# A two-softmax attention layer: the distance product moves to VectorE, layer norm 1 to VectorE and ScalarE, and the input and concat splits are shared out anew

## The chip, the cores and the metric

The kernel runs on one core of a Trainium2 chip. The metric is the device time in microseconds (us) of one execution. TensorE (PE) multiplies, VectorE (DVE) and ScalarE (ACT) work on vectors, GpSimd (POOL) is a fourth vector engine that sees SBUF alone, SyncE (SP) issues the DMAs.

## The reference, cut to what matters

The layer takes `x` and `ctx` of 16 x 256 x 512 (batch, rows, features), 16 heads of 32 features.

```
q, k = proj(x, Wk, bk), proj(ctx, Wk, bk);  v = proj(ctx, Wv, bv)
scores  = q k^T / sqrt(32);  allow = lower triangle
s       = softmax(where(allow, scores, -1e32)) * allow
dist    = sqrt(clip((sum(s) - cumsum(s)) * |i - j|, 0))
effect  = clip(exp(-softplus(gamma_head) * dist), 1e-5, 1e5)
attn    = softmax(where(allow, scores * effect, -1e32))
x1      = layer_norm(x + (attn v) Wo^T + bo, ln1_w, ln1_b)
out     = layer_norm(x1 + relu(x1 W1^T + b1) W2^T + b2, ln2_w, ln2_b)
```

## The kernel before, in words

Every fp32 product of size is made of three passes of fp32r: each operand is split into a high part (a cast to fp32r) and a low part (the value minus its high part), and PE adds hi*hi, hi*lo and lo*hi (`three_passes`, L228 to L230). The first part of the program is attention for batch after batch, to about 1080 us; the second is the two feed-forward products for 8 groups of 512 rows, and it is not touched.

Attention treats the 16 heads of a batch as four quads of 4 heads (`c` = 0 to 3). A quad's 256 query rows are cut into 8 blocks of 32 rows; 4 heads times 32 rows fill the 128 partitions. By the causal mask block b needs 32(b+1) keys, so a quad is 8 pieces of 32 to 256 columns, 1152 in all, kept beside one another in `w_sb` with one more column each (1160). For one quad, in this order:

- PE makes the scores in three groups of pieces (`scores`, L463); DVE adds the mask and takes the maxima (`mask_scores`, L823) and scales them (nm1, L831).
- ACT takes the first exponential (`first_exp`, L632, 8 instructions). DVE sums along the keys (`running_sums`, scan L835), takes reciprocals (zi, L840 and L841) and multiplies them by gamma squared (gz, L843). Keys are laid out from last to first, so the running sum is what remains.
- POOL multiplies the sums by the distance (`times_distance`, L1091, one instruction of 1160 columns against the table `dist`). ACT takes 8 logarithms, with gz as the scale of each piece (`logs`, L643), then twice an exponential over all 1160 columns (`effect`, L649 and L651): the root and the decay.
- DVE clips (L847), multiplies by the scores and takes maxima (`decayed_scores`, L852, 8 instructions with 8 short reads of the accumulator), and scales (nm2, L857). ACT takes the second exponential (`second_exp`, L660) with its sums.
- PE transposes the result (L481), ACT copies it (`turned`, L671), PE multiplies it by the values (`attend_quad`, L493 to L506). ACT copies the spread reciprocals of the sums (`reciprocals`, L678), which DVE prepared (`totals`, L862 and L867) and PE spread; DVE scales the result (`concat`, L872) and POOL splits it into `cc_hi` and `cc_lo` (`split_concat`, L1099 and L1101).

When the four quads are there, PE multiplies by Wo (`project_rows`), DVE adds the residual (L880) to which POOL has added the bias (`add_bias`, L1086), takes the moments (L885, L889), and layer norm 1 follows: POOL makes 1/sqrt(var + eps) (`deviation`, L1107 and L1109), DVE subtracts the mean and multiplies (`normalise`, L894), POOL multiplies by the weight and adds the bias (`scale_shift`, L1113 and L1116).

The order on each engine is written out by hand in its own `step(i, ...)`. Step i holds work of three batches: the scores and first halves of batch i (`now`), the second halves of batch i-1 (`last`), and the projection and layer norm of batch i-2 (`older`). Steps 2 to 13 run in a loop of two steps a turn, steps 0, 1 and 14 to 17 are written out. Each engine works through its list in order and waits on semaphores. PE has two score banks, so the third group of a quad waits until DVE has masked the first. The inputs of batch i+1 are split in step i: DVE casts the high parts (L761, L762) once PE has made the last q and k of batch i, POOL subtracts (L1065).

Of the kernel before, what the change touches and what calls it, by code (L numbers as in the profile page):

```python
# [21 lines left out]
def build(nc, x_rows, x_t, ctx_t, wk, bk, wv, bv, wo, bo, gammas, ln1_w, ln1_b,  # L22
# [43 lines left out]
    with ExitStack() as whole:  # L66
# [11 lines left out]
        tiny = tensor(whole, "tiny", [P, 1])  # L78

# [11 lines left out]
        dist = tensor(ph1, "dist", [P, QW])  # L91
# [76 lines left out]
        t_ok = sem("t_ok")  # L168
# [22 lines left out]
        norm1_ok = sem("norm1_ok")  # L191
# [74 lines left out]
        def _(sp):  # L266
# [41 lines left out]
            def step(i, slot, now, last, older, ahead, load):  # L308
# [291 lines left out]
        def _(act):  # L600
# [141 lines left out]
        def _(dve):  # L742
# [101 lines left out]

            def decayed_scores(i, c):
# [27 lines left out]

            def residual(i, t):
# [157 lines left out]
        def _(pool):  # L1032
# [28 lines left out]
            def split_inputs(i):  # L1061
                for n, (raw, hi, lo) in enumerate(((x_raw, x_hi, x_lo), (c_raw, c_hi, c_lo))):

                    pool.wait_ge(xc_hi_ok, 2 * i + n + 1)
                    nc.gpsimd.tensor_tensor(lo[:], raw[:], hi[:].bitcast(F32), ALU.subtract).then_inc(xc_lo_ok, 1)  # L1065

            split_inputs(0)
# [21 lines left out]
            def times_distance(i, c):  # L1089
                pool.wait_ge(zi_ok, NQ * i + c + 1)  # L1090
                nc.gpsimd.tensor_tensor(w_sb[:, c], w_sb[:, c], dist[:], ALU.mult).then_inc(t_ok, 1)  # L1091

            def split_concat(i, c):
                pool.wait_ge(cc_ok, NQ * i + c + 1)
                if c == 0 and not (isinstance(i, int) and i == 0):
# [4 lines left out]
                pool.wait_ge(cc_hi_ok, NQ * i + c + 1)  # L1100
                nc.gpsimd.tensor_tensor(cc_lo[:, c], cc_sb[:, c % 2], cc_hi[:, c].bitcast(F32),  # L1101
                                        ALU.subtract).then_inc(cc_lo_ok, 1)

# [122 lines left out]
```

## Time and profile before

| | us |
|---|---|
| median of 3 runs | 1838.32 (1836.55 to 1838.41) |
| the profiled execution, its time | 1838.58 |
| its span in the trace | 1836.8 |
| PE busy | 1521.6 (83%) |
| DVE busy | 1187.0 (65%) |
| ACT busy | 1052.9 (57%) |
| POOL busy | 709.8 (39%) |

The shares are means over two parts with different limits. The page's slices show it; each digit is a fortieth of the span, in tenths, and PEclk is the granted clock of PE:

```profile
PE   3768768767876876776687479999999999999996
...
DVE  5899989989989989989998963322222222222223
ACT  1699879778877978978898842222222222222221
POOL 6334545445454554545444565230303030303030
PEclk9899879878988988888898789999999999999998
```

In the first 23 slices DVE is at 8 to 9 tenths and PE at 6 to 8; in the rest PE is at 9 and DVE at 2 to 3.

### The profile page before, as it was taken

The page shows a single profiled execution, that of the slowest core. Times are in us where ns is not written, and L with a number is a line of the kernel's source. Part 1 is how long each engine was busy: PE and PEld are TensorE (multiplying, and loading weights), DVE is VectorE, ACT ScalarE, POOL GpSimd, SP SyncE. Part 2 cuts the span into 40 slices and gives each one's busy share as a digit, 9 for nine tenths or more (in the row PEclk, how much of TensorE's full clock was granted, in tenths as well). Part 3 has the DMA queues.
Part 4 walks back from the last instruction along what each step waited for, and adds up shares of the span by engine and source line. Part 5 has one row for each costly group of instructions (what it writes and reads, how often), then busy time and mean ns, then how long its engine had stood idle before and what let it go on. Part 6 is the DMA issues. An engine that isn't in the chain of part 4 may idle for free.

```text
span 1836.8 us, 33343 instructions
## 1 busy us (share of the span) xinstructions
PE 1521.6 (83%) x11520; PEld 1198.3 (65%) x11520; DVE 1187.0 (65%) x3207; ACT 1052.9 (57%) x2786; POOL 709.8 (39%) x451
## 2 busy tenths in 40 slices
PE   3768768767876876776687479999999999999996
PEld 3656646555655655665466358888888888888885
DVE  5899989989989989989998963322222222222223
ACT  1699879778877978978898842222222222222221
POOL 6334545445454554545444565230303030303030
PEclk9899879878988988888898789999999999999998
DMA  3001011101101101110100224010101010101000
GB/s 149 24 24 36 15 47 36 47 14 47 36 14 47 36 21 41 37 47 13 47 13 12 87 69 138 12 47 0 47 1 46 0 46 0 46 0 46 0 23 23
DMA packets 28889, 65.87 MB, mean 36 GB/s; under 512 B 2864, under 2 KB 2864, under 8 KB 28336
## 3 DMA queue, kind: packets, MB, share of 16 engines
q1 hardware_dynamic: 28720, 63.72, 10.2%
q8 instruction: 93, 1.52, 0.3%
q14 instruction: 76, 0.62, 0.1%
HBM read 46.94 MB, written 16.78 MB: 35 GB/s over the span
## 4 chain that ended last, share of the span: by engine, by line
PE 55%; DVE 31%; issue 8%; POOL 2%; ACT 1%; DMA 1%; DVEq 0%; SPq 0%; POOLq 0%; ACTq 0%
PE bank L228 16%; PE bank L229 16%; PE bank L230 16%; DVE sw_sb L852 7%; DVE sw_sb L847 5%; PE bank L463 4%; DVE sw_sb L835 4%; DVE gz L843 3%; DVE sw_sb L823 3%; DVE zi_wide L867 2%; POOL rstd L1107 2%; PE bank L481 1%; DMA sw_sb<-wo 1%; PE bank L375 1%; POOL rstd L1109 1%
## 5 line engine op out<-in xcount | busy, mean ns | idle before, releaser
L994 DVE TENSOR_TENSOR h_lo<-h_sb,h_hi 128x512 fp32r<-128x512 f32 x128 | 98.0, 766 | 505.9 <-ACT h_hi L734 505.9
L729 ACT ACTIVATE h_sb<-bank,b_col 128x512 f32<-128x512 f32 x128 | 88.3, 690 | 536.7 <-PE bank L230 536.7
L463 PE MATMUL bank<-qk_sb 32*32 32x256 f32 (+7 forms) x4096 | 179.8, 310 | 230.9 <-DVE m L823 214.9
L463 PEld LDWEIGHTS bank<-qk_sb 32*32 32x32 f32 x4096 | 117.7, 114 | 298.3 <-issue 268.3
L1091 POOL TENSOR_TENSOR sw_sb<-sw_sb,dist 128x1160 f32<-128x1160 f32 x64 | 171.5, 2680 | 300.7 <-DVE zi L841 300.7
L660 ACT ACTIVATE p_sb<-sw_sb,nm 128x32 f32<-128x32 f32 (+7 forms) x512 | 205.2, 407 | 108.4 <-DVE nm L857 108.4
L643 ACT ACTIVATE sw_sb<-sw_sb,tiny,gz 128x160 f32<-128x160 f32 (+7 forms) x512 | 210.8, 502 | 1.1 <-DVE gz L843 1.1
L228 PE MATMUL bank<-ffw,h_hi 128*128 128x512 f32 x512 | 203.9, 398 | 2.5 <-DVE h_lo L994 2.5
L228 PE MATMUL bank<-xt_hi,ffw 128*128 128x512 f32 x512 | 202.8, 396 | 0.9 <-DVE cc_sb L872 0.9
L229 PE MATMUL bank<-xt_lo,ffw 128*128 128x512 f32 x512 | 203.1, 397 | 0.0
L230 PE MATMUL bank<-xt_hi,ffw 128*128 128x512 f32 x512 | 202.8, 396 | 0.0
L230 PE MATMUL bank<-ffw,h_lo 128*128 128x512 f32 x512 | 202.6, 396 | 0.0
L229 PE MATMUL bank<-ffw,h_hi 128*128 128x512 f32 x512 | 202.5, 395 | 0.0
L1158 POOL TENSOR_SCALAR rstd<-mv 128x4 f32<-128x4 f32 x8 | 1.8, 228 | 486.5 <-DVE mv L983 486.5
L852 DVE CUSTOM_DVE_ANT_0 sw_sb<-sw_sb 128x160 f32<-128x160 f32 (+7 forms) x512 | 160.8, 377 | 12.2 <-DVE sw_sb L847 12.2
L632 ACT ACTIVATE e_sb<-sw_sb,nm 128x160 f32<-128x160 f32 (+7 forms) x512 | 163.1, 405 | 8.9 <-DVE nm L831 8.9
L835 DVE TENSOR_TENSOR_SCAN sw_sb<-carry,e_sb 128x1160 f32<-128x1160 f32 x64 | 163.9, 2561 | 0.0
L823 DVE CUSTOM_DVE_ANT_0 sw_sb<-bank,mask 128x256 f32<-128x256 f32 (+7 forms) x512 | 129.8, 303 | 47.5 <-PE bank L463 29.3
L843 DVE TENSOR_SCALAR gz<-zi,gamma 128x8 f32<-128x8 f32 x64 | 138.4, 2163 | 2.3
L228 PEld LDWEIGHTS bank<-ffw,h_hi 128*128 128x128 f32 x512 | 96.2, 188 | 25.8 <-issue 2.9
L228 PEld LDWEIGHTS bank<-xt_hi,ffw 128*128 128x128 f32 x512 | 96.4, 188 | 24.8 <-DVE cc_sb L872 1.4
L229 PEld LDWEIGHTS bank<-xt_lo,ffw 128*128 128x128 f32 x512 | 96.4, 188 | 23.9
(125 smaller groups left out, 3619.3 us busy)
## 6 DMA issues: line engine op xcount, KB each, us to landing
x_raw<-x_t SPq DMA_DIRECT2D x16, 512.0 KB, 3.5
c_raw<-ctx_t SPq DMA_DIRECT2D x16, 512.0 KB, 4.4
xrow<-x_rows SPq DMA_DIRECT2D x16, 512.0 KB, 3.6
x_rows<-u_sb SPq DMA_DIRECT2D x16, 512.0 KB, 2.8
w_raw<-w SPq DMA_DIRECT2D x32, 256.0 KB, 3.1
x<-x_rows SPq DMA_DIRECT2D x8, 1024.0 KB, 7.8
out<-y_sb SPq DMA_DIRECT2D x7, 1024.0 KB, 5.1
sw_sb<-wk SPq DMA_DIRECT2D x1, 1024.0 KB, 4.7
```

The source lines that it names most:

```text
L228: nc.tensor.matmul(dst, a_hi, b_hi, start=start, stop=False)
L229: nc.tensor.matmul(dst, a_hi, b_lo, start=False, stop=False)
L230: return nc.tensor.matmul(dst, a_lo, b_hi, start=False, stop=stop)
L463: mm = nc.tensor.matmul(s_bank[n % 2][rows, at:at + WIDTH[b]], qk_sb[rows, c % 2, 0, R * b:R * b + R], qk_sb[rows, c % 2, 1, S - WIDTH[b]: ...
L632: e = nc.scalar.activation(e_sb[:, c % 2, W_AT[b] + 1:W_AT[b] + 1 + WIDTH[b]], s_sb[:, c, S_AT[b]:S_AT[b] + WIDTH[b]], ACT.Exp, scale=SCAL ...
L643: r = nc.scalar.activation(w, w, ACT.Ln, scale=gz[:, c, SLOT[b]:SLOT[b] + 1], bias=tiny[:])
L660: e = nc.scalar.activation(p_sb[:, at:at + WIDTH[b]], w_sb[:, c, W_AT[b]:W_AT[b] + WIDTH[b]], ACT.Exp, scale=SCALE, bias=nm2[:, c, b:b + 1 ...
L823: m = nc.vector.tensor_tensor_reduce(out=s_sb[:, c, S_AT[b]:S_AT[b] + WIDTH[b]], in0=s_bank[n % 2][:, at:at + WIDTH[b]], in1=mask[:, 0:WID ...
L835: nc.vector.tensor_tensor_scan(w_sb[:, c], carry[:], e_sb[:, c % 2], 0.0, ALU.mult, ALU.add).then_inc(scan_ok, 1)
L843: nc.vector.tensor_scalar(gz[:, c], zi[:, c], gamma2[:, c:c + 1], None, ALU.mult).then_inc(gz_ok, 1)
L852: r = nc.vector.tensor_tensor_reduce(out=w, in0=w, in1=s_sb[:, c, S_AT[b]:S_AT[b] + WIDTH[b]], scale=1.0, scalar=NEG, op0=ALU.mult, op1=AL ...
L1091: nc.gpsimd.tensor_tensor(w_sb[:, c], w_sb[:, c], dist[:], ALU.mult).then_inc(t_ok, 1)
```

## The change

- `times_distance` on POOL is gone. DVE does it in `decay`: 8 instructions a quad, each (sum * gz) * distance, in one product. `dist` shrinks to one table of 256 columns. `logs` becomes one ACT instruction of 1160 columns.
- Layer norm 1: POOL's `deviation` and `scale_shift` are gone. ACT takes exp(-0.5 ln(var + eps)) in a new `deviation`, behind `first_exp(i, 3)`. DVE's `normalise` is four instructions: (u - mean) * weight for two tiles, then, when ACT's result is there, times it plus the bias.
- Inputs: POOL casts the high parts (`inputs_high`), DVE subtracts (`inputs_low`). Concat: POOL casts (`concat_high`), DVE subtracts (`concat_low`).
- Opening: POOL fills `dist` by one conversion in place of a memset and eight.

The core of the diff:

```diff
@@ DVE
+            def inputs_low(i):
+                for n, (raw, hi, lo) in enumerate(((x_raw, x_hi, x_lo), (c_raw, c_hi, c_lo))):
+                    dve.wait_ge(xc_hi_ok, 2 * i + n + 1)
+                    nc.vector.tensor_tensor(lo[:], raw[:], hi[:].bitcast(F32), ALU.subtract).then_inc(xc_lo_ok, 1)
+            def decay(i, c):
+                dve.wait_ge(gz_ok, NQ * i + c + 1)
+                for b in ORDER:
+                    w = w_sb[:, c, W_AT[b]:W_AT[b] + WIDTH[b]]
+                    r = nc.vector.scalar_tensor_tensor(w, w, gz[:, c, SLOT[b]:SLOT[b] + 1], dist[:, 0:WIDTH[b]],
+                                                       ALU.mult, ALU.mult)
+                r.then_inc(r_ok, 1)
+            def concat_low(i, c):
+                dve.wait_ge(cc_hi_ok, NQ * i + c + 1)
+                nc.vector.tensor_tensor(cc_lo[:, c], cc_sb[:, c % 2], cc_hi[:, c].bitcast(F32),
+                                        ALU.subtract).then_inc(cc_lo_ok, 1)
             def normalise(i):
+                for t in range(RT):
+                    dve.wait_ge(mv1_ok, RT * i + t + 1)
+                    nc.vector.scalar_tensor_tensor(u_sb[:, t], u_sb[:, t], mv1[:, t, 0:1], l1w_bc[:],
+                                                   ALU.subtract, ALU.mult).then_inc(scaled1_ok, 1)
                 dve.wait_ge(rstd1_ok, i + 1)
                 for t in range(RT):
-                    nc.vector.tensor_scalar(u_sb[:, t], u_sb[:, t], mv1[:, t, 0:1], rstd1[:, t:t + 1],
-                                            ALU.subtract, ALU.mult).then_inc(norm1_ok, 1)
+                    dve.wait_ge(scaled1_ok, RT * i + t + 1)
+                    nc.vector.scalar_tensor_tensor(u_sb[:, t], u_sb[:, t], rstd1[:, t:t + 1], l1b_bc[:],
+                                                   ALU.mult, ALU.add).then_inc(x1_ok, 1)
@@ ACT
-                act.wait_ge(gz_ok, NQ * i + c + 1)
-                act.wait_ge(t_ok, NQ * i + c + 1)
-                for b in ORDER:
-                    w = w_sb[:, c, W_AT[b]:W_AT[b] + WIDTH[b]]
-                    r = nc.scalar.activation(w, w, ACT.Ln, scale=gz[:, c, SLOT[b]:SLOT[b] + 1], bias=tiny[:])
-                r.then_inc(log_ok, 1)
+                act.wait_ge(r_ok, NQ * i + c + 1)
+                nc.scalar.activation(w_sb[:, c], w_sb[:, c], ACT.Ln, bias=tiny[:]).then_inc(log_ok, 1)
+            def deviation(i):
+                act.wait_ge(mv1_ok, RT * i + RT)
...
+                nc.scalar.activation(rstd1[:], mv1[:, :, 1], ACT.Ln, bias=eps[:]).then_inc(ve1_ok, 1)
+                act.wait_ge(ve1_ok, i + 1)
+                nc.scalar.activation(rstd1[:], rstd1[:], ACT.Exp, scale=-0.5).then_inc(rstd1_ok, 1)
@@ ACT, step
                         first_exp(i, c)
+                    if c == 3 and older:
+                        deviation(i - 2)
@@ POOL
+            def inputs_high(i, done):
+                pool.wait_ge(xraw_in, 16 * i + 16)
+                pool.wait_ge(craw_in, 16 * i + 16)
+                if done:
+                    pool.wait_ge(qk_mm, NQ * i)
+                    pool.wait_ge(v_mm, RT * i)
...
+                nc.gpsimd.tensor_copy(x_hi[:], x_raw[:]).then_inc(xc_hi_ok, 1)
+                nc.gpsimd.tensor_copy(c_hi[:], c_raw[:]).then_inc(xc_hi_ok, 1)
```

Three places of the order, each in the second step of the loop. First DVE at the end of a step, from the scaled maxima of quad 3 on. Before:

```order
L831 TENSOR_SCALAR nm<-m 128x8
L885 BN_STATS bn<-u_sb 128x6 x2
L889 BN_AGGR mv<-bn 128x2 x2
L835 SCALAR_TENSOR_TENSOR sw_sb<-carry,e_sb 128x1160
L840 RECIPROCAL zi<-sw_sb 128x4
L841 RECIPROCAL zi<-sw_sb 128x4
L843 TENSOR_SCALAR gz<-zi,gamma 128x8
L894 TENSOR_SCALAR u_sb<-u_sb,mv,rstd 128x512 x2
...
L862 RECIPROCAL z<-z 128x8
L867 TENSOR_TENSOR zi_wide<-z,delta 128x256
L847 TENSOR_SCALAR sw_sb<-sw_sb 128x1160
```

and now:

```order
L833 TENSOR_SCALAR nm<-m 128x8
L901 BN_STATS bn<-u_sb 128x6 x2
L905 BN_AGGR mv<-bn 128x2 x2
L837 SCALAR_TENSOR_TENSOR sw_sb<-carry,e_sb 128x1160
L842 RECIPROCAL zi<-sw_sb 128x4
L843 RECIPROCAL zi<-sw_sb 128x4
L845 TENSOR_SCALAR gz<-zi,gamma 128x8
L910 SCALAR_TENSOR_TENSOR u_sb<-u_sb,mv,l1w_bc 128x512 x2
L915 SCALAR_TENSOR_TENSOR u_sb<-u_sb,rstd,l1b_bc 128x512 x2
...
L873 RECIPROCAL z<-z 128x8
L878 TENSOR_TENSOR zi_wide<-z,delta 128x256
```

The one pair in `normalise` became two pairs; the second (the one that reads `rstd`) waits for ACT. It stands ahead of the totals of quad 3 and of the whole second half of quad 0.

Then ACT at the end of the same step, from the logarithms of quad 1 on. Before:

```order
L643 ACTIVATE sw_sb<-sw_sb,tiny,gz 128x32
L649 ACTIVATE sw_sb<-sw_sb 128x1160
L651 ACTIVATE sw_sb<-sw_sb 128x1160
L678 COPY cc_sb<-bank 128x256
...
L623 ACTIVATE qk_sb<-bank,bk_col 128x512
L632 ACTIVATE e_sb<-sw_sb,nm 128x160
...
L632 ACTIVATE e_sb<-sw_sb,nm 128x32
...
L671 COPY pt_sb<-bank 128x512
```

and now:

```order
L640 ACTIVATE sw_sb<-sw_sb,tiny 128x1160
L645 ACTIVATE sw_sb<-sw_sb 128x1160
L647 ACTIVATE sw_sb<-sw_sb 128x1160
L674 COPY cc_sb<-bank 128x256
L623 ACTIVATE qk_sb<-bank,bk_col 128x512
L632 ACTIVATE e_sb<-sw_sb,nm 128x160
...
L632 ACTIVATE e_sb<-sw_sb,nm 128x32
L681 ACTIVATE rstd<-mv,eps 128x2
L683 ACTIVATE rstd<-rstd 128x2
L667 COPY pt_sb<-bank 128x512 x3
```

`rstd` stands behind the copy of q and k of quad 1 of the next batch (the second L623) and behind the 8 exponentials of quad 3 (`e_sb`), ahead of the copies of the transposed probabilities (`pt_sb`).

Last, POOL over a part of the step, from the second pair of concat splits on. Before:

```order
L1099 CAST cc_hi<-cc_sb 128x256
L1101 TENSOR_TENSOR cc_lo<-cc_sb,cc_hi 128x256
...
L1086 TENSOR_TENSOR xrow<-xrow,bo_bc 128x1024
...
L1091 TENSOR_TENSOR sw_sb<-sw_sb,dist 128x1160
...
L1065 TENSOR_TENSOR x_lo<-x_raw,x_hi 128x1024
...
L1065 TENSOR_TENSOR c_lo<-c_raw,c_hi 128x1024
...
L1099 CAST cc_hi<-cc_sb 128x256
L1101 TENSOR_TENSOR cc_lo<-cc_sb,cc_hi 128x256
...
L1091 TENSOR_TENSOR sw_sb<-sw_sb,dist 128x1160
```

and now:

```order
L1134 CAST cc_hi<-cc_sb 128x256
...
L1134 CAST cc_hi<-cc_sb 128x256
...
L1125 TENSOR_TENSOR xrow<-xrow,bo_bc 128x1024
...
L1103 CAST x_hi<-x_raw 128x1024
L1104 CAST c_hi<-c_raw 128x1024
...
L1134 CAST cc_hi<-cc_sb 128x256
...
L1134 CAST cc_hi<-cc_sb 128x256
```

The distance products (L1091) and the subtractions are gone; the bias (`xrow`) keeps its place, and the casts of the inputs stand where the subtractions stood. On DVE the second concat product of a step is now followed by `decay`:

```order
L883 TENSOR_TENSOR cc_sb<-bank,cc_sb 128x256
L852 SCALAR_TENSOR_TENSOR sw_sb<-sw_sb,gz,dist 128x160
L852 SCALAR_TENSOR_TENSOR sw_sb<-sw_sb,gz,dist 128x128
...
L852 SCALAR_TENSOR_TENSOR sw_sb<-sw_sb,gz,dist 128x32
L887 TENSOR_TENSOR cc_lo<-cc_sb,cc_hi 128x256
...
L873 RECIPROCAL z<-z 128x8
L878 TENSOR_TENSOR zi_wide<-z,delta 128x256
```

The low part `cc_lo` comes behind the 8 products of `decay`, and the totals behind it; before, the totals or masked scores came at once behind `cc_sb`.

## Rows read from the trace of the kernel before

**Rows 1.** Busy us per engine in a stretch, with (x instructions), granted clock at the end.

```profile
100.00:1000.00 900.00, 678.54 (x7270) 521.17 (x7272) 836.93 (x2513) 758.15 (x2186) 443.83 (x263) 0.87 0.09 32
```

**Rows 2.** One line's instructions, 785 to 860 us: min/median/max ns, first and last start.

```profile
L843 DVE TENSOR_SCALAR gz<-zi,gamma x5: 231/2754/2762, 793.6 to 857.4; 128x8 f32<-128x8 f32 x5
```

**Rows 3.** DVE groups by shape, 100 to 1000 us: busy, mean ns | idle before.

```profile
L843 DVE TENSOR_SCALAR gz<-zi,gamma 128x8 f32<-128x8 f32 x57 | 124.4, 2182 | 2.0
...
L847 DVE TENSOR_SCALAR sw_sb<-sw_sb 128x1160 f32<-128x1160 f32 x56 | 101.1, 1805 | 0.0
...
L852 DVE CUSTOM_DVE_ANT_0 sw_sb<-sw_sb 128x160 f32<-128x160 f32 x56 | 45.0, 804 | 10.6 <-DVE sw_sb L847 10.6
...
L852 DVE CUSTOM_DVE_ANT_0 sw_sb<-sw_sb 128x128 f32<-128x128 f32 x56 | 23.0, 411 | 0.0
...
L867 DVE TENSOR_TENSOR zi_wide<-z,delta 128x256 f32<-128x256 f32 x56 | 51.5, 920 | 1.9
...
L894 DVE TENSOR_SCALAR u_sb<-u_sb,mv,rstd 128x512 f32<-128x512 f32 x26 | 43.6, 1717 | 4.0 <-POOL rstd L1109 4.0
...
L761 DVE CAST x_hi<-x_raw 128x1024 fp32r<-128x1024 f32 x14 | 9.5, 677 | 0.0
...
L823 DVE CUSTOM_DVE_ANT_0 sw_sb<-bank,mask 128x192 f32<-128x192 f32 x56 | 20.0, 357 | 17.5 <-PE bank L463 16.9
```

**Rows 4.** DVE in order of time, one step: start us, us, [idle before].

```profile
761.39 0.75 DVE L847 TENSOR_SCALAR sw_sb<-sw_sb 128x1160 f32<-128x1160 f32 x1
...
762.33 0.33 DVE L852 CUSTOM_DVE_ANT_0 sw_sb<-sw_sb 128x160 f32<-128x160 f32 x1 [0.19 <-DVE sw_sb L847]
...
762.58 0.29 DVE L852 CUSTOM_DVE_ANT_0 sw_sb<-sw_sb 128x128 f32<-128x128 f32 x1
...
764.28 0.17 DVE L857 TENSOR_SCALAR nm<-m 128x8 f32<-128x8 f32 x1
...
765.73 0.43 DVE L867 TENSOR_TENSOR zi_wide<-z,delta 128x256 f32<-128x256 f32 x1
...
772.34 0.23 DVE L843 TENSOR_SCALAR gz<-zi,gamma 128x8 f32<-128x8 f32 x1
```

**Rows 5.** DVE in order of time, end of the last group.

```profile
1827.56 0.55 DVE L1019 TENSOR_SCALAR y_sb<-y_sb,mv,rstd 128x512 f32<-128x512 f32 x1 [1.57 <-POOL rstd L1160]
...
1832.14 0.75 DVE L1025 SCALAR_TENSOR_TENSOR y_sb<-y_sb,rstd,l2b_bc 128x512 f32<-128x512 f32 x1
...
1832.81 0.75 DVE L1022 SCALAR_TENSOR_TENSOR y_sb<-y_sb,mv,l2w_bc 128x512 f32<-128x512 f32 x1
```

**Rows 6.** POOL in order of time, the same step.

```profile
729.31 1.00 POOL L1099 CAST cc_hi<-cc_sb 128x256 fp32r<-128x256 f32 x1
...
734.82 2.39 POOL L1086 TENSOR_TENSOR xrow<-xrow,bo_bc 128x1024 f32<-128x1024 f32 x1
```

**Rows 7.** POOL groups by shape, whole run.

```profile
L1048 POOL CAST dist<-cc_sb 128x256 f32<-128x256 int32 x1 | 0.4, 403 | 0.1
```

**Rows 8.** PE in order of time, the same step.

```profile
733.99 1.51 PE L463 MATMUL bank<-qk_sb 32*32 32x224 f32 x40
...
741.03 0.28 PE L230 MATMUL bank<-c_hi,wk_lo 128*128 128x256 f32 x1
...
765.40 1.50 PE L463 MATMUL bank<-qk_sb 32*32 32x192 f32 x24 [3.79 <-DVE m L823]
...
766.83 1.22 PE L493 MATMUL bank<-zi_wide,head_ones 128*128 128x256 f32 x2
...
771.49 0.36 PE L228 MATMUL bank<-x_hi,wk_hi 128*128 128x256 f32 x1
```

**Rows 9.** ACT in order of time, the same step.

```profile
774.72 0.69 ACT L623 ACTIVATE qk_sb<-bank,bk_col 128x512 f32<-128x512 f32 x1 [0.36 <-PE bank L230]
...
775.31 2.54 ACT L632 ACTIVATE e_sb<-sw_sb,nm 128x160 f32<-128x160 f32 x8
```

**Rows 10.** Stretch of 5 us as in rows 1, behind the idle time of rows 8.

```profile
765.00:770.00 5.00, 4.60 (x45) 2.77 (x46) 4.46 (x23) 5.00 (x21) 1.63 (x3) 0.50 0.00 0
```

More of the change, by code:

```diff
@@ L78, in build @@
         tiny = tensor(whole, "tiny", [P, 1])
+        eps = tensor(whole, "eps", [P, 1])
         ph1 = ExitStack()
@@ L167, in build @@
         gz_ok = sem("gz_ok")
-        t_ok = sem("t_ok")
+        r_ok = sem("r_ok")
         log_ok = sem("log_ok")
@@ L902, in step @@
                     concat(i - 2, 2)
+                if last:
+                    decay(i - 1, 2)
                 if now:
                     mask_scores(i, 0, (1, 2))
+                if older:
+                    concat_low(i - 2, 2)
                 if last:
@@ L914, in step @@
                     weights_high(3)
+                if last:
+                    decay(i - 1, 3)
+                if older:
+                    concat_low(i - 2, 3)
                 if last:
@@ L927, in step @@
                 if last and not now:
-                    dve.wait_ge(t_ok, NQ * B)
                     weights_high(0)
                     weights_high(1)
+                if now:
+                    decay(i, 0)
                 if ahead:
-                    split_inputs(i + 1, True)
+                    inputs_low(i + 1)
                 if last:
@@ L947, in step @@
                     mask_scores(i, 2, (1, 2))
+                if last:
+                    concat_low(i - 1, 0)
+                if now:
                     running_sums(i, 1)
@@ L954, in step @@
                     concat(i - 1, 1)
+                if now:
+                    decay(i, 1)
                 if last:
+                    concat_low(i - 1, 1)
                     totals(i - 1, 2)
@@ L1043, in _ @@
             for t, value in ((mask, 0.0), (ident, 0.0), (delta, 0.0), (head_ones, 0.0), (carry, 1.0), (e_sb, 0.0),
-                             (p_sb, 0.0), (half, -0.5), (tiny, R_TINY)):
+                             (p_sb, 0.0), (half, -0.5), (tiny, R_TINY), (eps, EPS_LN)):
                 then(nc.gpsimd.memset(t[:], value))
-            then(nc.gpsimd.memset(dist[:], 0.0))
-            for b in range(NB):
-                then(nc.gpsimd.tensor_copy(dist[:, W_AT[b]:W_AT[b] + WIDTH[b]], iota_i[:, 0:WIDTH[b]]))
+            then(nc.gpsimd.tensor_copy(dist[:], iota_i))
             for h in range(HQ):
@@ L1059, in _ @@
                 then(nc.gpsimd.memset(carry[:, W_AT[b]:W_AT[b] + 1], 0.0))
[L1061 to L1067, printed above, removed]
+            def inputs_high(i, done):
[4 more added lines that the diff above has]
+                    pool.wait_ge(v_mm, RT * i)
+                alone(pool)
+                nc.gpsimd.tensor_copy(x_hi[:], x_raw[:]).then_inc(xc_hi_ok, 1)
+                nc.gpsimd.tensor_copy(c_hi[:], c_raw[:]).then_inc(xc_hi_ok, 1)
+            inputs_high(0, False)
             for n, (hi, lo) in enumerate(((wv_hi, wv_lo), (wo_hi, wo_lo))):
@@ L1180, in _ @@
             over_groups(pool, group)
-CONSTS = 43
+CONSTS = 36
 def group_bytes(g, slot):
```

60 lines of the change are left out of this document (11 added, 49 removed).

## The prediction, made before the changed kernel was run

> **What bounds the kernel now.** The slices first: in the first 23 of 40 DVE is the fullest engine, in the rest PE is, and the change leaves that rest alone. From 100 to 1000 us DVE is busy for 837 of 900 us, ACT for 758, PE for 679 at a mean granted clock of 0.87 [rows 1]. So DVE's list sets the time of attention, and the question is what one step (one batch) of that list takes. gz of the same quad starts at 793.6 and again at 857.4 [rows 2]: a step without the loop's jump takes 63.8 us. The chain of waits names the same engine there, with gz and the clip among its longest pieces.
>
> Then the groups by shape. Much of DVE's busy time is no work. gz multiplies 8 columns, takes 2.18 us in the mean, and 0.23 where POOL runs nothing beside it [rows 3, 4]. It starts just as POOL begins its 1160-column distance product and ends with it. The clip, the first two mask products, the spread of the totals and the norm show the same.
>
> **What goes, for one step of DVE.** Mean less undisturbed duration, times count: gz 4 x (2.18 - 0.23) = 7.8; clip 4 x (1.81 - 0.75) = 4.2; first two products of the decayed scores 4 x (0.80 - 0.33 + 0.41 - 0.29) = 2.4; totals 4 x (0.92 - 0.43) = 2.0; norm 2 x (1.72 - 0.55) = 2.3 [rows 3 to 5]. Sum 18.7 us of standing behind POOL. Also the wait for the third score group, 17.5 us over 14 batches or 1.3 a step, since `decay` now fills that place at two of the quads; the wait for POOL's rstd, 4.0 over 13 or 0.3 [rows 3]; the two casts, 2 x 0.6 = 1.2 start to start [rows 3]; the norm's two products themselves, 2 x 0.47 = 0.9. Together 22.4, and 63.8 - 22.4 = 41.4.
>
> **What comes.** *The distance.* DVE's eight mask products of the decayed scores have the same eight widths and two inputs; they run from 762.33 to about 764.2, 1.9 us [rows 4]. The new product also reads gz per partition. At 512 columns such a product follows another after 0.67 us [rows 5]. Bounds for eight: 1.9 (as the mask products) and 2.7 (half of 0.67 for each). I take 2.3, so 4 x 2.3 = 9.2. *Low parts.* A product of 256 columns and two inputs costs 0.43, 0.35 start to start (the next starts 0.08 before the end, as for the others): 4 x 0.35 = 1.4 for the concat. Two of 1024: at most 4 x 0.67 = 2.7 for both, I take 2.3. *Norm.* 4 x 0.67 = 2.7 [rows 5]. Sum 15.6, and DVE's own list is 41.4 + 15.6 = 57.0 us. If nothing new waited, a step would be 6.8 us shorter. What follows is about whether that holds.
>
> **P, POOL beside DVE.** POOL keeps the bias (2.39 us) and the concat casts [rows 6]. The cast at 729.31 stood behind the clip, which ended at 730.06, and was over at 730.31: 0.3 us undisturbed. Before, the concat product was followed by masked scores read from PSUM, which POOL did not hold up. Now `decay` comes at once behind three of the four, with two inputs in SBUF, and so meets three casts (3 x 0.33) and, behind the second of them, the bias: 1.0 + 2.4 = 3.4. Bounds: 2.0 (part of the bias falls beside masked scores) and 4.0. The Trainium skill (SBUF, section Who interferes with whom) says that a DVE instruction with two SBUF inputs contends with a GpSimd instruction that reads SBUF; it would put the whole reading time of POOL on DVE, and the means of rows 3 agree with it.
>
> **A, PE runs dry ahead of quad 1.** In quad 1 PE can make the third score group only when DVE has masked the first. In the traced step both came together: PE made 40 score products from 733.99 in one piece, and the last q, k product of quad 3 started at 741.03 [rows 8]. DVE now reaches that mask later: two decays 4.6, two low parts 0.7, P 3.1 in front of it, less 4.0 of blocks and waits that stood there; net about 4.4. PE then idles about 3.9 us. Behind an idle time of 3.79 us PE worked at a granted clock of 0.50 (1.2 GHz) [rows 8, 10]. So the third group takes 1.5 in place of 0.9 (DVE waits 0.6) and the values come at half speed: DVE waits 1.1 for them. A = 1.7, bounds 0 (the clock holds) and 2.2.
>
> **B, the input casts.** POOL may cast only when PE has made the last q and k of the batch, 7 us behind that mask at full clock, near 10 at half. DVE gets there after value rows 1.2, masks 1.4, scan and reciprocals 3.0, `decay` 2.3 and A 1.7: 9.6. Then both casts come, and the first low part cannot begin before POOL is out of the second. A conversion of 256 columns took 0.40 with its start [rows 7]; four times the 0.3 above gives 1.1 for 1024. Bounds 0.6 and 2.4 (a two-input product of that width [rows 6]) for each. B = 2.3, bounds 1.0 and 4.4.
>
> **C, rstd on ACT.** This is the new wait that I rate highest. ACT's list has rstd behind the copy of quad 1's next q and k and the eight exponentials of quad 3. In the trace PE begins `attend_quad` of quad 2 at 766.83, after the spread totals (765.73 + 0.43); it goes on to transposes and to q, k from 771.49; ACT copies at 774.72 and ends the exponentials at 775.31 + 2.54 = 777.85 [rows 4, 8, 9]. That is 11.0 us from attend. With 0.1 for the handoff and 0.6 for two small activations (0.32 is the mean of the eight), rstd is there 0.43 + 0.1 + 11.0 + 0.6 = 12.1 us after DVE starts the totals. DVE itself needs from 765.73 to gz's end at 772.57 6.8, less 0.3 for the wait that goes, plus the first norm pair 1.3: 7.8. Wait 4.3. Until 771.49 PE ran at half clock; at full clock the 4.7 us could shrink by 2.3 at most, and the wait would be 2.0. In between, since PE idles nearly 3 us ahead of attend (the decay of quad 1 now stands there): C = 3.3. Both sides start at the totals, so neither the cost of `decay` nor P moves C. Behind the waiting pair stand the totals of quad 3 and the second half of quad 0, for which ACT waits at the start of the next step.
>
> The Trainium skill (ScalarE: Activation LUTs, section What ACT_TABLE_LOAD costs) has about 280 ns for a short ACTIVATE with a pointer bias and 186 ns without; by that the two small ones cost 0.5, near my 0.6, and C hardly moves. It also says that a per-partition operand costs some 93 ns. That makes ACT lighter with one logarithm, but ACT is not what the step waits for, apart from C.
>
> **Sum.** 57.0 + P 3.4 + A 1.7 + B 2.3 + C 3.3 = 67.7 us against 63.8: +3.9 a step. Fourteen steps (2 to 15) have all of it: +55. Steps 0, 1, 16 and 17 hold parts of both sides; I count 0. The opening loses seven of eight conversions at up to 0.4 [rows 7]: -3. The profiled execution took 1838.58, the median is 1838.32, so the same sum serves: 1838.3 + 52 = 1890 us.
>
> **Rivals.** *Faster (22%).* PE keeps its clock and stays fed: A = 0, B = 1.0, C = 2.0, and `decay` costs 1.9. Then 57.0 - 1.6 + 3.4 + 3.0 = 61.8, -2.0 a step, -28 - 3: about 1808. The point is new waits of less than 6.8 us a step together. For it: PE's 7 us from masks to q, k are all at full clock in the trace. Against: C alone takes a third of the gain even then, and PE's list gets longer idle times before quad 1 and before attend.
> *Dearer (15%).* POOL converts to fp32r at the pace of its two-input work (2.4 us for 1024) and `decay` costs 2.7: +2.1 and +1.6, 71.4, so +7.6 a step or +103: 1941.
> *No change (5%).* The waits just eat the 6.8 us: 1834 to 1842, within 0.2%, which is what a measurement of this kernel can tell.
> *The forecast (58%),* 1860 to 1925: C and P as above, A and B between their bounds.
> That the locks don't go away could be a rival too: that gz is slow for a reason of its own. But 0.23 at 772.34 in the same loop speaks against it, and I put it inside the dearer case.
>
> All low bounds give 57.0 - 1.6 + 2.0 + 0 + 1.0 + 2.0 = 60.4 (about 1788), all high ones over 73 (about 1965). They hardly come together; 8 in 10 lie in 1812 to 1940. Slower by over 0.2%: 0.58 + 0.15 = 0.73; same 0.05; faster 0.22.
>
> **What would show it.** gz at 0.23 us throughout and the clip at 0.75: the release is real. `decay` at 2.3 us for eight with one product drawn out by the bias: P. Idle time of DVE before the value rows and before `x_lo`: A and B. Above all idle time of DVE of 2 to 4 us before the second norm pair, released by ACT's rstd, in each step: C. PE's mean clock from 100 to 1000 us below 0.87. If DVE shows under 0.5 us before that pair, my C is wrong, and with it the sign is open; if eight products take over 3 us, the distance is mis-sized.

## The result, and the profile after

The changed kernel takes 1849.27 us (median of 4 runs, 1848.86 to 1850.51) against 1838.04 for the kernel before on the same chip (1836.55 to 1838.41): ratio 1.0064, 95% interval 1.0046 to 1.0081. It is slower by 11 us. I had forecast slower by 52.

The page's first part gives each engine's busy time over the whole span of 1847.7 us:

```profile
PE 1532.9 (83%) x11520; PEld 1212.6 (66%) x11520; DVE 1143.1 (62%) x3815; ACT 937.1 (51%) x2370; POOL 291.9 (16%) x252
```

POOL lost 418 us of work, ACT 116 and DVE 44, and yet the time rose. The stretch from 100 to 1000 us, with the columns of [rows 1]:

```profile
100.00:1000.00 900.00, 676.28 (x7122) 523.88 (x7126) 783.68 (x3001) 644.58 (x1788) 82.93 (x96) 0.86 0.09 32
```

DVE is busy for 784 of 900 us where it was 837. So it now stands idle for 116 us there, before for 63. The holds are gone and waits have come. This is gz of one step, against [rows 2]:

```profile
L845 DVE TENSOR_SCALAR gz<-zi,gamma x4: 230/230/231, 799.5 to 845.9; 128x8 f32<-128x8 f32 x4
```

DVE's groups by shape, 100 to 1000 us, busy and mean ns | idle before, against [rows 3]:

```profile
L858 DVE TENSOR_SCALAR sw_sb<-sw_sb 128x1160 f32<-128x1160 f32 x56 | 42.2, 754 | 0.0
...
L764 DVE TENSOR_TENSOR x_lo<-x_raw,x_hi 128x1024 fp32r<-128x1024 f32 x13 | 26.3, 2025 | 15.9 <-POOL x_hi L1103 15.9
...
L878 DVE TENSOR_TENSOR zi_wide<-z,delta 128x256 f32<-128x256 f32 x55 | 23.4, 425 | 1.9
...
L825 DVE CUSTOM_DVE_ANT_0 sw_sb<-bank,mask 128x192 f32<-128x192 f32 x55 | 19.4, 353 | 2.0 <-PE bank L463 1.1
...
L915 DVE SCALAR_TENSOR_TENSOR u_sb<-u_sb,rstd,l1b_bc 128x512 f32<-128x512 f32 x26 | 18.4, 748 | 51.5 <-ACT rstd L683 51.5
...
L863 DVE CUSTOM_DVE_ANT_0 sw_sb<-sw_sb 128x160 f32<-128x160 f32 x56 | 18.2, 325 | 12.7 <-DVE sw_sb L858 12.7
...
L815 DVE TENSOR_TENSOR v_sb<-bank,bv_bc 128x512 f32<-128x512 f32 x26 | 17.9, 688 | 5.6 <-PE bank L230 5.6
```

The clip is at 0.754 us (it was 1.805), the first product at 0.325 (0.804), the totals at 0.425 (0.920). The wait for the third score group fell from 17.5 us to 2.0. New are 51.5 us of waiting for ACT's `rstd`, in 13 batches 4.0 each, and 15.9 for POOL's cast of x.

Now one step in order of time, start and length first; DVE:

```profile
783.59 1.41 DVE L915 SCALAR_TENSOR_TENSOR u_sb<-u_sb,rstd,l1b_bc 128x512 f32<-128x512 f32 x2 [4.01 <-ACT rstd L683]
...
803.01 4.58 DVE L852 SCALAR_TENSOR_TENSOR sw_sb<-sw_sb,gz,dist 128x160 f32<-128x160 f32 x8
...
814.71 0.69 DVE L815 TENSOR_TENSOR v_sb<-bank,bv_bc 128x512 f32<-128x512 f32 x1 [0.41 <-PE bank L230]
815.32 2.31 DVE L852 SCALAR_TENSOR_TENSOR sw_sb<-sw_sb,gz,dist 128x160 f32<-128x160 f32 x8
818.86 2.03 DVE L764 TENSOR_TENSOR x_lo<-x_raw,x_hi 128x1024 fp32r<-128x1024 f32 x1 [1.23 <-POOL x_hi L1103]
820.81 1.21 DVE L764 TENSOR_TENSOR c_lo<-c_raw,c_hi 128x1024 fp32r<-128x1024 f32 x1
```

And POOL in the same step:

```profile
803.26 0.40 POOL L1134 CAST cc_hi<-cc_sb 128x256 fp32r<-128x256 f32 x1 [10.06 <-DVE cc_sb L883]
803.62 2.41 POOL L1125 TENSOR_TENSOR xrow<-xrow,bo_bc 128x1024 f32<-128x1024 f32 x1
817.79 1.04 POOL L1103 CAST x_hi<-x_raw 128x1024 fp32r<-128x1024 f32 x1 [11.76 <-PE bank L230]
818.77 1.05 POOL L1104 CAST c_hi<-c_raw 128x1024 fp32r<-128x1024 f32 x1
```

The eight products of `decay` take 2.31 us with nothing beside them. With a concat cast and the bias beside them they take 4.58. `x_lo` first waits 1.23 us for the first cast and then stands 0.8 us behind the second.

ACT ahead of the wait for `rstd`, in order of time:

```profile
780.02 0.69 ACT L623 ACTIVATE qk_sb<-bank,bk_col 128x512 f32<-128x512 f32 x1 [4.38 <-PE bank L230]
780.60 2.54 ACT L632 ACTIVATE e_sb<-sw_sb,nm 128x160 f32<-128x160 f32 x8
783.04 0.28 ACT L681 ACTIVATE rstd<-mv,eps 128x2 f32<-128x2 f32 x1
783.36 0.20 ACT L683 ACTIVATE rstd<-rstd 128x2 f32<-128x2 f32 x1
```

DVE had the moments ready at 775.3 us. ACT stood idle from 775.6 to 780.0 in front of a copy of q and k, and made `rstd` only behind it and the eight exponentials. So an instruction that had nothing to wait for stood on ACT's list behind one that waited for PE.

### The profile page after: what moved, and what is told of

It reads as the page before. It is cut to its first block, busy times and chain, and to the rows that moved or that the text cites. A ratio compares the mean times of both kernels' runs of the same rounds, so it can differ in the third digit from the quotient of the medians.

```text
span 1847.7 us, 33263 instructions
## 1 busy us (share of the span) xinstructions
PE 1532.9 (83%) x11520; PEld 1212.6 (66%) x11520; DVE 1143.1 (62%) x3815; ACT 937.1 (51%) x2370; POOL 291.9 (16%) x252
## 4 chain that ended last, share of the span: by engine, by line
PE 61%; DVE 28%; issue 7%; ACT 2%; POOL 1%; DVEq 0%; ACTq 0%; POOLq 0%
PE bank L228 17%; PE bank L229 17%; PE bank L230 17%; DVE sw_sb L852 6%; DVE sw_sb L863 5%; DVE sw_sb L837 4%; DVE sw_sb L825 3%; PE bank L481 3%; PE bank L463 3%; DVE sw_sb L858 2%; ACT e_sb L632 2%; PE bank L503 1%; PE bank L493 1%; DVE cc_lo L887 1%; DVE cc_sb L883 1%
## 5 line engine op out<-in xcount | busy, mean ns | idle before, releaser
L463 PE MATMUL bank<-qk_sb 32*32 32x256 f32 (+7 forms) x4096 | 173.6, 304 | 209.8 <-DVE m L825 192.6
L852 DVE SCALAR_TENSOR_TENSOR sw_sb<-sw_sb,gz,dist 128x160 f32<-128x160 f32 (+7 forms) x512 | 189.1, 438 | 0.0
L1134 POOL CAST cc_hi<-cc_sb 128x256 fp32r<-128x256 f32 x64 | 27.8, 435 | 742.1 <-DVE cc_sb L883 623.4
L863 DVE CUSTOM_DVE_ANT_0 sw_sb<-sw_sb 128x160 f32<-128x160 f32 (+7 forms) x512 | 124.3, 308 | 14.3 <-DVE sw_sb L858 14.2
L623 ACT ACTIVATE qk_sb<-bank,bk_col 128x512 f32<-128x512 f32 x64 | 43.5, 681 | 154.4 <-PE bank L230 154.4
L481 PE MATMUL bank<-ident,p_sb 128*128 128x128 f32 x768 | 113.2, 306 | 0.0
```

What stands on the lines that cost most here:

```text
L463: mm = nc.tensor.matmul(s_bank[n % 2][rows, at:at + WIDTH[b]], qk_sb[rows, c % 2, 0, R * b:R * b + R], qk_sb[rows, c % 2, 1, S - WIDTH[b]: ...
L481: mm = nc.tensor.transpose(pt_bank[n][:, P * m:P * m + P], p_sb[:, at:at + P], ident[:])
L852: r = nc.vector.scalar_tensor_tensor(w, w, gz[:, c, SLOT[b]:SLOT[b] + 1], dist[:, 0:WIDTH[b]], ALU.mult, ALU.mult)
L863: r = nc.vector.tensor_tensor_reduce(out=w, in0=w, in1=s_sb[:, c, S_AT[b]:S_AT[b] + WIDTH[b]], scale=1.0, scalar=NEG, op0=ALU.mult, op1=AL ...
```

## The experiments

Before was timed again beside each set of kernels (1837.79 to 1838.40). Differences from the changed kernel are against its 1849.3. In the diffs `...` marks lines left out; where a fence says "in short", its lines name the edit and are not the code.

### The early rstd

```diff
@@ ACT, step
                     if c > 0 and last:
                         reciprocals(i - 1, c - 1)
+                    if c == 3 and older:
+                        deviation(i - 2)
...
                         first_exp(i, c)
-                    if c == 3 and older:
-                        deviation(i - 2)
```

> ACT makes rstd (its two small activations) ahead of the copy of the next batch's q and k of quad 1 and of the eight exponentials of quad 3, otherwise the changed kernel. Theory (the wait on rstd is 4.0 us of every full step and nothing else stands behind it): DVE shows no idle time before the second norm pair, 14 steps are 4.0 us shorter, 1849 - 56 = 1793 us, faster than both kernels. Rival (the wait only hides another one, on PE's scores at the start of the next step, or on PE's chain in quad 3): the idle time turns up at the first masked scores of a step, and the time falls by less than half of that, 1822 to 1849.

Measured: 1796.16 us (1795.67 to 1796.9), ratio to before 0.9771 (0.9755 to 0.9787), 53 us less than the changed kernel. Its DVE groups, 100 to 1000 us:

```profile
L825 DVE CUSTOM_DVE_ANT_0 sw_sb<-bank,mask 128x256 f32<-128x256 f32 x58 | 24.4, 421 | 19.4 <-issue 9.7 <-PE bank L463 8.2
...
L764 DVE TENSOR_TENSOR x_lo<-x_raw,x_hi 128x1024 fp32r<-128x1024 f32 x13 | 23.1, 1777 | 11.0 <-POOL x_hi L1103 11.0
...
L915 DVE SCALAR_TENSOR_TENSOR u_sb<-u_sb,rstd,l1b_bc 128x512 f32<-128x512 f32 x28 | 19.7, 746 | 0.0
```

The wait is gone. 53 us over 14 steps are 3.8 a step, against the 4.0 that stood before L915. The near match is a net figure: `x_lo` now waits and stands less (11.0 us and a mean of 1.78, where it was 15.9 and 2.03), and the first masks wait more for PE's scores (8.2 us, where it was 0.6). Two activations of 0.5 us together, placed behind a copy and eight exponentials, decide the sign of the change.

### The late bias

```diff
@@ POOL, step
                     concat_high(i - 2, 3)
+                    if last:
+                        pool.wait_ge(wide_ok, NQ * (i - 1) + 1)
                     add_bias(i - 2)
```

> POOL adds the bias only when DVE has spread the totals of quad 0, so beside masked scores that DVE reads from PSUM, and not beside decay; otherwise the changed kernel. Theory (POOL's bias takes a whole 2.3 us of DVE's list by holding up one product of decay): decay of quad 3 takes 2.4 in place of 4.5 us, 14 steps are 2.2 shorter, about 1818 us. Rival (the gain is eaten by PE, which is then late with the values of quad 1 or the last q and k): 1835 to 1849, with the idle times of DVE before the value rows and before x_lo longer than 0.4 and 1.2.

Measured: 1800.34 us (1799.87 to 1803.25), ratio 0.9791 (0.9775 to 0.9808), 49 us less than the changed kernel and more than the 31 that P alone is worth. DVE in order of time:

```profile
706.40 2.47 DVE L852 SCALAR_TENSOR_TENSOR sw_sb<-sw_sb,gz,dist 128x160 f32<-128x160 f32 x8
...
716.10 3.89 DVE L852 SCALAR_TENSOR_TENSOR sw_sb<-sw_sb,gz,dist 128x160 f32<-128x160 f32 x8
719.91 1.21 DVE L764 TENSOR_TENSOR x_lo<-x_raw,x_hi 128x1024 fp32r<-128x1024 f32 x1
```

The first row is the place of the 4.58: now 2.47. That makes 2.1 us, 30 over 14 steps, as expected. The rest came from further on. DVE reaches the mask of quad 1 earlier, and PE idles 1.61 us there instead of 3.62. PE's clock stays at 2.4 GHz there (granted 1.00 in each microsecond from 708 to 716), the 0.4 us before the value rows are gone, and POOL's cast of x starts 7.0 us behind the third score group of quad 1 rather than 8.5. The casts then draw out `decay` of quad 0 by 1.6 us, but the 2.0 us of B at `x_lo` are gone, as its 1.21 shows. So a delay ahead of quad 1 is paid on DVE and in part once more through PE: 2.1 us a step on DVE, and some 0.5 at the value rows and masks and 0.4 at the casts behind it. A step without the loop's jump is 3.3 us shorter (61.51 against 64.84), which leaves 0.3 that I have not traced.

### Layer norm 1 back on POOL

```diff
@@ in short: DVE, normalise
-  (u - mean) * weight for two tiles; wait for rstd1_ok; (times rstd, plus bias) for two tiles
+  wait for rstd1_ok; (u - mean) * rstd for two tiles
@@ POOL, end of the step
+                if older:
+                    deviation(i - 2)
+                    scale_shift(i - 2)
```

> Layer norm 1 as in the kernel before (rstd, weight and bias on POOL, one product a tile on DVE), the distance and the splits as in the changed kernel. Theory (the norm's move costs 4.0 us of waiting and 1.8 us of DVE's own work a step, and saves POOL's 4.8 us of weight and bias, which held up DVE's spread of the totals and clip): -5.8 + 0.3 + 4.3 = -1.2 a step, about 1832 us. Rival (POOL's two large products fall mostly beside work that they do not hold up): -4 or more a step, below 1795.

Measured: 1853.81 us (1850.78 to 1856.8), ratio 1.0078 (1.0059 to 1.0097). The theory missed: the time rose by 5 instead of falling by 17. DVE's groups in this kernel:

```profile
L848 DVE TENSOR_SCALAR sw_sb<-sw_sb 128x1160 f32<-128x1160 f32 x56 | 70.2, 1253 | 0.0
...
L868 DVE TENSOR_TENSOR zi_wide<-z,delta 128x256 f32<-128x256 f32 x55 | 51.2, 931 | 1.9
...
L805 DVE TENSOR_TENSOR v_sb<-bank,bv_bc 128x512 f32<-128x512 f32 x26 | 17.9, 689 | 11.6 <-PE bank L231 11.6
```

POOL's two passes hold the clip (1.253 us in place of 0.754) and the totals (0.931 in place of 0.425): 4 x (0.50 + 0.51) = 4.0 us a step. The waits for values and for the third score group grow by 13.8 us in all, 1.0 a step; the mean clock is 0.84. Against that stand 3.7 for the rstd wait and 1.8 for the lighter norm on DVE. That makes -0.5 a step. From POOL's bias instruction of step 2 to that of step 15 the trace has 860.1 us, and the changed kernel's 861.1, so -0.1 a step; 0.4 remain untraced. The rise of the total stands behind that, in the last two steps (62.6 and 36.6 us between the bias instructions, where they were 58.9 and 34.3); its cause stays open. What is shown: in the full steps the holds that come with POOL's norm, with the waits for PE beside them, cost about as much as the late `rstd`.

### Low parts behind the products, and casts on ACT

The first kernel swaps two calls on DVE, so that the casts have time. The second makes the same swap and lets ACT cast.

```diff
@@ DVE, step (both)
-                if ahead:
-                    inputs_low(i + 1)
                 if last:
                     decayed_scores(i - 1, 2)
+                if ahead:
+                    inputs_low(i + 1)
@@ ACT, step (the second kernel alone; POOL casts only batch 0)
+                    if c == 1 and ahead:
+                        inputs_high(i + 1)
```

> DVE makes the decayed scores of quad 2 before the low parts of the inputs, otherwise the changed kernel. Theory A (POOL's two input casts take their 2.1 us from whatever two-input or two-port work DVE has there): the clip and the mask products are drawn out by about 2 us in place of the idle time, 1840 to 1850. Theory B (the cost is the dependence, not the port): 2.0 us a step vanish, about 1821.

Measured: 1848.62 us (1845.86 to 1850.6), ratio 1.0059 (1.0042 to 1.0075): no change. Where `x_lo` had waited, DVE now runs

```profile
746.70 0.89 DVE L863 CUSTOM_DVE_ANT_0 sw_sb<-sw_sb 128x160 f32<-128x160 f32 x1 [0.19 <-DVE sw_sb L858]
...
747.52 1.12 DVE L863 CUSTOM_DVE_ANT_0 sw_sb<-sw_sb 128x128 f32<-128x128 f32 x1
```

two products of 0.33 and 0.29 us, each held while POOL casts: 1.4 us. The wait became a hold.

> ACT casts the high parts of the inputs of the next batch, behind its copy of quad 3's q and k, and DVE makes the decayed scores of quad 2 before the low parts; POOL casts only batch 0; otherwise the changed kernel. Theory (the 2.0 us of the input casts are the port that POOL and DVE share, and ACT is not at it): DVE has neither the idle time before x_lo nor a drawn-out clip or product there, 2.0 us a step, about 1821 us. Rival (DVE then waits for PE, with residual or masked scores, or ACT is late with quad 1's exponentials): 1835 to 1850.

Measured: 1846.56 us (1845.04 to 1847.12), ratio 1.0044 (1.0028 to 1.0061). The products are clean again, and DVE waits a little later:

```profile
747.71 0.33 DVE L873 CUSTOM_DVE_ANT_0 sw_sb<-sw_sb 128x160 f32<-128x160 f32 x1 [0.19 <-DVE sw_sb L868]
...
753.27 0.42 DVE L835 CUSTOM_DVE_ANT_0 sw_sb<-bank,mask 128x256 f32<-128x256 f32 x1 [0.53 <-PE bank L463]
```

This wait, 1.16 us before the residual and 0.28 before the next masks are 1.97 us together, all for PE. So the rival was right: DVE then waits for PE, and taking the casts away buys next to nothing (2.7 us).

### The fixes together

The early rstd, the late bias and the casts on ACT with the swap, in one kernel; then the same without the ACT casts and the swap.

> The changed kernel with rstd early on ACT, the bias beside masked scores, the input casts on ACT and the low parts behind the products of quad 2. Theory (the waits add up, since they stand at different places): 3.9 + 3.3 + 1.6 (what the casts still cost where the bias is late) = 8.8 us a step, 123 us, about 1726 us. Rival (PE becomes the bound in part of each step, as the 0.9 us a step of waits for scores with the early rstd suggest): 1740 to 1765, with waits of DVE for PE of over 1 us a step.

Measured: 1741.34 us (1738.15 to 1748.99), ratio 0.9482 (0.9452 to 0.9511): 96 us under before, the best version. The theory's 1726 missed by 15 us, and the rival held, with its range of 1740 to 1765. The longest waits of DVE in the stretch are now for PE:

```profile
L835 DVE CUSTOM_DVE_ANT_0 sw_sb<-bank,mask 128x256 f32<-128x256 f32 x58 | 24.4, 421 | 19.6 <-PE bank L463 11.5 <-issue 6.6
...
L906 DVE TENSOR_TENSOR u_sb<-bank,xrow 128x512 f32<-128x512 f32 x32 | 22.0, 688 | 17.7 <-PE bank L230 17.7
```

> The changed kernel with the early rstd and the late bias together, and the input casts still on POOL. Theory (the two waits are separate items of DVE's list): the savings add up, 1849.3 - 53.1 - 49.0 = 1747. Rival (with both waits gone PE's list binds, or POOL's input casts, pushed onto the decay of quad 0, cost more once DVE comes earlier): 1755 to 1775. Either way it also tells what the casts on ACT gave in the best version (1741.3): 6 us by the theory, 14 and more by the rival.

Measured: 1751.64 us (1750.9 to 1752.73), ratio 0.9526 (0.951 to 0.9542). The two savings come out at 97.7 of 102.1 us: they are nearly separate items. The casts on ACT with the swap, worth 2.7 us alone, are worth 10 here, between the theory's 6 and the rival's 14.

### One part at a time

The distance alone (before with `decay` on DVE and one logarithm a quad, all else as it was), and the changed kernel with both splits as before (DVE casts, POOL subtracts).

```diff
@@ in short: the distance alone, POOL and DVE against before
-                    times_distance(i, c)      # POOL, 4 a step
+                    decay(i, c)               # DVE, 4 a step
@@ in short: the old splits, against the changed kernel
-  inputs_high, concat_high on POOL; inputs_low, concat_low on DVE
+  split_inputs on DVE and POOL; split_concat on POOL
```

> Only the first part of the change, put into the kernel before: DVE's decay in the same places and one logarithm a quad; splits and norm stay as they were. Theory (POOL's distance product cost DVE its whole 2.68 us four times a step, and decay costs 2.23 and meets POOL's concat splits and bias): -10.7 + 8.9 - 1.3 (wait for the third score group) + 4.3 (splits and bias beside decay) = +1.2 a step, about 1855 us. Rival (the distance is the gain of the change and the other parts lose it): -4 a step or more, below 1785.

Measured: 1857.44 us (1856.9 to 1858.54), ratio 1.0108 (1.0092 to 1.0125).

> The changed kernel with the splits of inputs and concat as before (DVE casts the inputs, POOL subtracts; POOL does both halves of the concat). Theory: DVE's list is 1.1 + 1.3 us shorter and the wait of 2.0 for the casts goes, but POOL's subtractions (2 x 2.4 and 4 x 0.75 us) now stand beside clip, mask products and decay and cost nearly their length, 4.4 + 2.2: +2.2 a step, about 1880 us. Rival (they fall beside work that they do not hold up): 1800 to 1830.

Measured: 1873.15 us (1872.43 to 1874.54), ratio 1.0191 (1.0174 to 1.0208). The clip in the one and in the other:

```profile
L851 DVE TENSOR_SCALAR sw_sb<-sw_sb 128x1160 f32<-128x1160 f32 x55 | 91.6, 1666 | 0.0
```

```profile
L863 DVE TENSOR_SCALAR sw_sb<-sw_sb 128x1160 f32<-128x1160 f32 x53 | 60.0, 1132 | 0.0
```

Both times lie within 7 us of the theory's. Read as a ladder, each against the kernel before: the distance alone +19; with the new splits +16 (the kernel with the norm on POOL); with the new norm instead +35; with both +11. Each part depends on the others, since each removes POOL work that would hold DVE. The splits give 24 us where the norm is on DVE and 4 where it is on POOL.

### POOL's work without its result

```diff
@@ POOL
+            def spare_product(i, c):
+                pool.wait_ge(zi_ok, NQ * i + c + 1)
...
+                nc.gpsimd.tensor_tensor(spare[:], carry[:], carry[:], ALU.mult).then_inc(spare_ok, 1)
```

> The changed kernel with one addition: POOL makes, once a quad and at the moment the reciprocals are there, a product of 1160 columns with two SBUF inputs (the table of ones times itself) into a spare tile that nobody reads. So the work that the change took from POOL stands there again, but nobody waits for its result. Theory (POOL's work alone holds DVE, and that is what made gz 2.18 us long): gz rises from 0.23 to 2 to 2.7 us, at least at three of the four quads, DVE's list gets 4 x 1.95 = 7.8 us a step, and the wait for rstd behind quad 2 shrinks by about the 2.5 us of the block that stands ahead of it; net 5.3 us a step over 14 steps, 74 us: 1923, and up to 1960 where the spare product also delays the concat cast behind it. Rival (gz was long for a reason of its own, or the blocks lie beside other waits): gz stays at 0.23, or the time stays within 1849 to 1865.

Measured: 1946.65 us (1944.98 to 1948.32), ratio 1.0585 (1.0567 to 1.0603), 97 us more than the changed kernel. gz on DVE, then the spare product on POOL:

```profile
813.99 2.19 DVE L847 TENSOR_SCALAR gz<-zi,gamma 128x8 f32<-128x8 f32 x1
```

```profile
814.04 2.12 POOL L1134 TENSOR_TENSOR spare<-carry 128x1160 f32<-128x1160 f32 x1 [8.73 <-DVE zi L845]
```

and the group behind the wait for rstd, 100 to 1000 us:

```profile
L917 DVE SCALAR_TENSOR_TENSOR u_sb<-u_sb,rstd,l1b_bc 128x512 f32<-128x512 f32 x22 | 15.6, 749 | 31.3 <-ACT rstd L685 31.3
```

A product that nobody reads turns gz from 0.23 into 2.19 us, just POOL's 2.12. The mean over 51 is 1.89, so 4 x 1.66 = 6.6 a step, and 97 / 14 is 6.9. The rstd wait shrank from 4.0 to 2.8 us (31.3 over 11 batches), by about half of the 2.5 expected, while the clips (0.83 us) and the first products (0.52) were longer than the changed kernel's 0.75 and 0.33. The time came out 24 us above the 1923 expected, inside the 1960 allowed. This shows for gz the mechanism on which my 18.7 us rested: it is a hold by POOL's instruction, not a cost of gz.

The Trainium skill (SBUF, section Who interferes with whom) says that a `tensor_scalar` on DVE can use the port pair that it shares with GpSimd, and that the one that issues first takes it for its whole instruction while the other is fully blocked. The full block agrees with 2.19 beside 2.12. The order does not show in the records: gz has the earlier start, by 0.05 us, and yet was the one held.

## Why the prediction was right in direction and wrong in size

One step was 64.84 us (792.80 to 857.64 on POOL's concat cast of quad 2; no jump of the loop lies in it), not 67.7. By the prediction's own terms:

| term | forecast | measured | bounds given |
|---|---|---|---|
| DVE's own list | 57.0 | 55.7 | |
| P, POOL beside DVE | 3.4 | 2.6 | 2.0 to 4.0 |
| A, PE dry ahead of quad 1 | 1.7 | 0.5 | 0 to 2.2 |
| B, the input casts | 2.3 | 2.0 | 1.0 to 4.4 |
| C, rstd on ACT | 3.3 | 4.0 | 2.0 to 4.3 |
| sum | 67.7 | 64.8 | |

The own list is the step less the four waits. P is two concat casts of 0.16 (2.47 less 2.31) and 2.27 for cast and bias (4.58 less 2.31); A is 0.41 before the value rows and some 0.1 before the masks. The sum is 2.9 us a step too high, 40 us over 14 steps, and 52 - 40 = 12 against the 11 measured. The opening gained its 3 us: DVE's first mask starts at 34.31 us and not at 37.28.

That 12 and 11 agree so well is in part luck. The first residual of step 2 and of step 14, in the kernel before and then in the changed one:

```profile
166.43 0.69 DVE L880 TENSOR_TENSOR u_sb<-bank,xrow 128x512 f32<-128x512 f32 x1
...
945.80 0.69 DVE L880 TENSOR_TENSOR u_sb<-bank,xrow 128x512 f32<-128x512 f32 x1
```

```profile
159.72 0.69 DVE L896 TENSOR_TENSOR u_sb<-bank,xrow 128x512 f32<-128x512 f32 x1
...
955.13 0.69 DVE L896 TENSOR_TENSOR u_sb<-bank,xrow 128x512 f32<-128x512 f32 x1
```

The changed kernel is 6.7 us ahead at step 2. So steps 0 and 1, which I had counted at 0, gained 3.7. Then it loses 16.0 in 12 steps, 1.3 a step and not the 1.0 of the traced one: a step with the loop's jump went from 66.7 to 68.2 us. The rest of the program loses 1.6. The two errors, of steps 0 and 1 and of the step with a jump, nearly cancel.

**The own list was the largest single error, 1.3 us.** The additions were nearly right: decay, low parts and norm, start to start, came to 15.2 against 15.6. The removals were too small, 23.4 in place of 22.4. I had left out the short scaling of the first maxima (L831, 0.312 us before, 0.171 after, 4 x 0.14 = 0.56), which POOL also held; the other 0.4 is spread over groups that I had not gone through.

**A failed in its step on the clock.** I let the third group of quad 1 run at half clock behind a long idle time, because [rows 8, 10] had it so. PE did idle, 3.62 us against my 3.9. But:

```profile
741.10 0.86 PE L463 MATMUL bank<-qk_sb 32*32 32x192 f32 x24 [3.62 <-DVE m L825]
...
742.93 0.63 PE L228 MATMUL bank<-wv_hi,c_hi 128*128 128x512 f32 x1
```

That is PE in order of time. Two stretches of 2 us from there on, with the granted clock third from the end of a row, and then one of the kernel before, ahead of the group of [rows 8]:

```profile
741.00:743.00 2.00, 1.90 (x28) 1.58 (x29) 1.90 (x12) 1.94 (x3) 0.00 (x0) 0.85 0.00 0
743.00:745.00 2.00, 2.00 (x6) 1.58 (x5) 2.00 (x2) 0.60 (x1) 0.00 (x0) 0.50 0.00 0
```

```profile
763.00:765.00 2.00, 0.00 (x0) 0.00 (x0) 1.89 (x16) 2.00 (x8) 0.00 (x0) 0.81 0.00 0
```

The group ran in 0.86 us, at 2.4 GHz, and the clock was at 1.2 GHz only from about 742.4 to 745.8, under the value products. In the kernel before it had fallen at about 764.2, when PE still stood idle. So the masks hardly waited, and the values a third of what I had (0.41 for 1.1). The slow stretch was not free: it made q and k late, and the cast with them (8.5 us behind the group, and 7.0 with the late bias, where the clock held). Little of that came back, since the casts cost 2.0 us in the one and 1.6 in the other. One idle time was not enough to place the drop. I had taken it from one row and put it 1.3 us too early.

**P: the overlap.** I had charged a full 1.0 for three casts. A cast of 0.40 us beside `decay` costs 0.16: the product of 128 columns, which starts 0.04 us behind the cast, takes 0.502 us in place of 0.348. One cast is counted in the 2.27. Why the product is not held for the cast's whole length is not shown.

**C was named rightly, place and releaser, and is a fifth larger than forecast.** The early rstd confirms it with 53 us in all. PE began attend behind an idle time, as I had said, and the transposes that followed took 2.48 us at half clock, which I had counted only in part:

```profile
772.50 0.67 PE L493 MATMUL bank<-zi_wide,head_ones 128*128 128x256 f32 x2 [2.77 <-DVE zi_wide L878]
...
774.54 2.48 PE L481 MATMUL bank<-ident,p_sb 128*128 128x128 f32 x12
```

All four waits came where forecast and the holds went away as forecast, so the sign rested on new waits of 9.1 us against the 6.8 that I had allowed, or 8.1 by the measured list. The likeliest case's own range, 1860 to 1925, did not hold the time: four terms were each taken a little high. I had worked out that range from A and B alone, and its lower edge wrongly. With A at 0 and B at 1.0 the step is 67.7 - 3.0 = 64.7 us, which gives 1848 and not 1860. So the bounds would have held the measured step, and the times from 1842 to 1860 stood in none of my cases. The sum of all high bounds was off as well: it is 73.5 us a step, about 1971 and not 1965.

## What to carry to other kernels

Work taken off POOL frees a second engine too: look for DVE instructions far longer than their columns and that end with POOL's, and count them all, the short ones included. Then ask where on the receiving engine the moved piece stands and who waits for it: here two activations of 0.5 us a step, behind an unrelated wait, cost 53 us, and one moved call gave them back. A term that several small waits make up is best given its error per step, times the steps, since 3 us a step are 40 in the end.

## What was new in the hardware's behaviour

- PE's granted clock fell about 1.3 us after work had begun again behind 3.62 us of idle time: the first group ran at 2.4 GHz (0.86 us for 24 products), the products from 742.5 on at 1.2 GHz (0.63 us against 0.40 for a 512-column one). In the kernel before, behind 3.79 us of idle time, it had fallen some 1.2 us before work began again, and the same group took 1.50 us.
- POOL casts 1024 columns to fp32r in 1.04 us; an addition of the same width with two inputs takes 2.41. ACT casts them in 1.04 to 1.05.
- An instruction of 8 columns on DVE is held for the whole of POOL's: 2.19 us beside 2.12.
- A product on DVE with a value per partition and two SBUF inputs takes 2.31 us for the eight of 32 to 256 columns, and 0.746 for one of 512. The eight mask products of the decayed scores, of the same widths, take about 1.9 [rows 4], some 0.05 less each.
